# A gated mixture of experts in fp32 parts: token loads before the operand store, lighter first units, and another end for the last group

**Trace summary.** How to read it: one execution, slowest core, us unless ns; L and a number is a source line. 1 busy time by engine, 2 the same in 40 slices (tenths; PEclk the granted TensorE clock), 3 DMA queues, 4 the chain that set the end, 5 groups by cost and what they waited for, 6 DMA issues and landing times.

```text
span 2199.2 us, 27465 instructions
## 1 busy us (share of the span) xinstructions
PE 2173.5 (99%) x9528; PEld 1789.7 (81%) x9528; DVE 1442.0 (66%) x2358; ACT 1185.4 (54%) x2190; POOL 0.2 (0%) x4
## 2 busy tenths in 40 slices
PE   9989999999999999999999999999999999999998
PEld 6778888888888888888888888888888888888887
DVE  8767656666666656665766666665676666665555
ACT  6555555555555555555555555555555455555454
POOL 0000000000000000000000000000000000000000
PEclk9999999999999999999999999999999999999999
DMA  5344743465335733474445624473247434572200
GB/s 213 137 167 167 302 173 153 174 253 227 150 147 187 294 131 115 170 266 188 170 174 216 264 117 176 158 286 161 107 181 270 192 152 181 200 273 95 98 29 39
DMA packets 65643, 393.20 MB, mean 179 GB/s; under 512 B 7456, under 2 KB 7456, under 8 KB 52640
## 3 DMA queue, kind: packets, MB, share of 16 engines
q1 hardware_dynamic: 65360, 390.92, 46.5%
q10 hardware_dynamic: 144, 0.52, 0.1%
HBM read 263.49 MB, written 130.02 MB: 179 GB/s over the span
## 4 chain that ended last, share of the span: by engine, by line
PE 93%; DVE 4%; DMA 1%; issue 1%; ACT 1%; SPq 0%; DVEq 0%; ACTq 0%
PE gu_ps L310 20%; PE gu_ps L311 20%; PE gu_ps L312 20%; PE down_ps L319 11%; PE down_ps L320 11%; PE down_ps L321 11%; DVE work L550 1%; DMA stage<-w 1%; DVE out_acc L559 1%; DMA xop<-x_copy 0%; DVE split L474 0%; SPq L205 0%; DVE h L622 0%; DVE h L620 0%; DVE u L614 0%
## 5 line engine op out<-in xcount | busy, mean ns | idle before, releaser
L310 PE MATMUL gu_ps<-xop,w_hi 128*128 128x512 f32 x2016 | 787.8, 391 | 13.9 <-DVE u L601 10.5
L312 PE MATMUL gu_ps<-xop,w_hi 128*128 128x512 f32 x2016 | 785.4, 390 | 0.0
L311 PE MATMUL gu_ps<-xop,w_lo 128*128 128x512 f32 x2016 | 785.3, 390 | 0.0
L601 DVE TENSOR_TENSOR u<-p_sb,gu_ps 128x512 f32<-128x512 f32 x288 | 197.9, 687 | 662.6 <-PE gu_ps L312 662.3
L467 ACT ACTIVATE h<-gu_ps 128x512 f32<-128x512 f32 x288 | 172.3, 598 | 557.4 <-PE gu_ps L312 557.4
L310 PEld LDWEIGHTS gu_ps<-xop,w_hi 128*128 128x128 f32 x2016 | 378.8, 188 | 101.0 <-DVE u L601 13.5
L319 PE MATMUL down_ps<-h_hi,w_hi 128*128 128x512 f32 x1152 | 449.4, 390 | 3.7 <-DVE work L550 3.7
L320 PE MATMUL down_ps<-h_hi,w_lo 128*128 128x512 f32 x1152 | 448.5, 389 | 0.0
L321 PE MATMUL down_ps<-h_lo,w_hi 128*128 128x512 f32 x1152 | 448.3, 389 | 0.0
L312 PEld LDWEIGHTS gu_ps<-xop,w_hi 128*128 128x128 f32 x2016 | 378.9, 188 | 79.2
L311 PEld LDWEIGHTS gu_ps<-xop,w_lo 128*128 128x128 f32 x2016 | 379.0, 188 | 77.4
(11 more groups left out here) (32 smaller groups left out, 690.6 us busy)
## 6 DMA issues: line engine op xcount, KB each, us to landing
xop<-x_scratch SPq DMA_DIRECT2D x32, 3584.0 KB, 12.9
w_scratch<-split SPq DMA_DIRECT2D x128, 576.0 KB, 3.1
w_hi<-w_scratch SPq DMA_DIRECT2D x64, 576.0 KB, 4.9
w_lo<-w_scratch SPq DMA_DIRECT2D x64, 576.0 KB, 6.0
acc_scratch<-out_acc SPq DMA_DIRECT2D x32, 1024.0 KB, 4.6
out_acc<-acc_scratch SPq DMA_DIRECT2D x32, 1024.0 KB
stage<-w SPq DMA_DIRECT2D x72, 384.0 KB, 5.6
x_scratch<-xop SPq DMA_DIRECT2D x4, 3584.0 KB, 11.0
```

The costliest lines, as they stand in the source:

```text
L310: nc.tensor.matmul(out, w_hi[:, s, c], xop[:, x, b, 0], start=first, stop=False, skip_group_check=True)
L311: nc.tensor.matmul(out, w_lo[:, s, c], xop[:, x, b, 0], start=False, stop=False, skip_group_check=True)
L312: return nc.tensor.matmul(out, w_hi[:, s, c], xop[:, x, b, 1], start=False, stop=True, skip_group_check=True)
L601: nc.vector.tensor_tensor(u2[:, n % 2], p7_sb[:], gu_ps[:, BY, :], ALU.add).then_inc(u2_done, 1)
```

**Timings so far.**

| what | value |
|---|---|
| time, median of 3 runs | 2201.82 us (2201.17 to 2202.57) |
| the profiled execution's own time | 2201.03 us |
| its span in the profile | 2199.2 us |
| TensorE matmuls busy | 2173.5 us (99%) |
| VectorE busy | 1442.0 us (66%) |
| ScalarE busy | 1185.4 us (54%) |
| chain that ended last, TensorE's share | 93% |
| chain that ended last, VectorE's share | 4% |
| DMA moved | 393.20 MB, mean 179 GB/s |

**Reference program.**

```python
g = jnp.einsum('bsd,edf->ebsf', h, Wg)
u = jnp.einsum('bsd,edf->ebsf', h, Wu)
expert_outs = jnp.einsum('ebsf,efd->ebsd', jax.nn.silu(g) * u, Wd)
expert_output = jnp.einsum('be,ebsd->bsd', gating_probs, expert_outs)
shared = jnp.einsum('bsf,fd->bsd', jax.nn.silu(h @ Sg) * (h @ Su), Sd)
sg = shared_gate_prob[:, :, None]
out = x + (1.0 - sg) * expert_output + sg * shared
```

**Change tried.** In the first expert's groups the loads of the next pair's tokens are issued ahead of the operand store, which moves two units later. Operand sums, high parts and low parts of the second pair are spread differently over the first eight units, the high parts of the second slice's weight sums come after the first silu, and the coefficients are computed one unit later. In every group the second tile's scaling and addition follow those of the first in the same unit, where they came at the start and the end of the next unit. In the last group u is multiplied by the gate coefficients before h is made, the down products of the last unit are ordered anew, and the down sums are added to the accumulator unscaled, the second tile in two halves with a transfer each.

```diff
--- before.py
+++ after.py
@@ -130,6 +130,11 @@
         scaled_done = [sem(f"scaled_done{t}") for t in range(2)]
         acc_done = [sem(f"acc_done{t}") for t in range(2)]
 
+
+        u_scaled = [sem(f"u_scaled{t}") for t in range(2)]
+        last_down = sem("last_down")
+        last_acc = sem("last_acc")
+
         block = ctx.enter_context(nc.Block())
         SUMS = slice(0, 4 * P)
         RAWS = slice(4 * P, NOPER * P)
@@ -156,22 +161,22 @@
 
 
         SUM_ORDER = (T3, T1, T2, T4)
-        HI_ORDER = (T3, T1, T2, B11, T4, B21, B22)
-        LO_ORDER = (T3, T1, T2, T4, B11, B21, B22)
-        SUM_STEPS = (((T3, T1), (), (), (), (T2,), (T4,), (), ()), ((T3,), (), (), (T1,), (T2,), (T4,), (), ()))
-        HI_STEPS = (((), (T3,), (T1,), (), (), (T2, B11), (T4, B21), (B22,)),
-                    ((), (T3,), (), (), (T1,), (T2, B11), (T4, B21), (B22,)))
-        LO_STEPS = (((), (), (T3,), (T1,), (), (), (T2, T4, B11), (B21, B22)),
+        SUM_STEPS = (((), (), (T3,), (T1,), (), (T2,), (T4,), ()), ((), (T3,), (), (T1,), (T2,), (T4,), (), ()))
+        HI_STEPS = (((), (), (), (T3,), (T1,), (B11,), (T2, B21, B22), (T4,)),
+                    ((), (), (T3,), (), (T1,), (T2, B11), (T4, B21), (B22,)))
+        LO_STEPS = (((), (), (), (), (T3,), (T1,), (T2, B11, B21), (T4, B22)),
                     ((), (), (), (T3,), (T1,), (T2,), (T4, B11), (B21, B22)))
 
         HI_FIRST = (B11, T3, T1, T2, B21, T4, B22)
         LO_FIRST = (B11, T3, T2, B21, T1, T4, B22)
 
         def hi_count(g, o):
-            return NX * g + (HI_ORDER if g else HI_FIRST).index(o) + 1
+            order = sum(HI_STEPS[g > 1], ()) if g else HI_FIRST
+            return NX * g + order.index(o) + 1
 
         def lo_count(g, o):
-            return NX * g + (LO_ORDER if g else LO_FIRST).index(o) + 1
+            order = sum(LO_STEPS[g > 1], ()) if g else LO_FIRST
+            return NX * g + order.index(o) + 1
 
         def prep_units(k):
 
@@ -267,13 +272,12 @@
                 if n == 1:
                     store_x(0)
                 if n == 2:
-                    for g in range(2, NP):
-                        for t in range(2):
-                            sp.dma_start(x_copy[g - 2, t], x_dram[2 * g + t]).then_inc(tokens_copied, 16)
-                if 1 <= g < NP and f == 0:
+                    for j in range(2 * (NP - 2)):
+                        sp.dma_start(x_copy[j // 2, j % 2], x_dram[j + 4]).then_inc(tokens_copied, 16)
+                if 1 <= g < NP - 1 and f == 0:
+                    load_whole(g + 1)
+                if 1 <= g < NP and f == 2:
                     store_x(g)
-                    if g + 1 < NP:
-                        load_whole(g + 1)
                 if ("sum", n + 1) in prepared:
                     load_raw(prepared["sum", n + 1])
                 if ("hi", n - 1) in prepared:
@@ -290,6 +294,11 @@
                 if f == 3 and NG - NP < g <= NG:
                     tp = (g - 1) % NP
                     for t in range(2):
+                        if g == NG and t == 1:
+                            for d in range(K):
+                                sp.wait_ge(last_acc, d + 1)
+                                sp.dma_start(out_dram[2 * tp + t][:, d], out_acc[:, (g - 1) % 2, t, d]).then_inc(stored, 16)
+                            continue
                         sp.wait_ge(acc_done[t], g)
                         sp.dma_start(out_dram[2 * tp + t], out_acc[:, (g - 1) % 2, t]).then_inc(stored, 16)
                 if f == 4 and 2 <= g + 1 < NG:
@@ -299,7 +308,7 @@
                         sp.wait_ge(stored, 32 * (g + 1 - 2 - (NG - NP) + 1))
                         sp.dma_start(out_acc[:, (g + 1) % 2].rearrange("p t k n -> p (t k n)"),
                                      acc_scratch[(g + 1) % NP]).then_inc(acc_landed[(g + 1) % 2], 32)
-            sp.wait_ge(stored, 32 * NP)
+            sp.wait_ge(stored, 16 * (2 * NP - 1 + K))
 
         @block.tensor
         def _(pe):
@@ -335,7 +344,7 @@
             zeros = xop[:, 1, 0, 0]
             for i in range(WARM):
                 nc.tensor.matmul(gu_ps[:, (BY, BZ)[i % 2], :], zeros[:, :P], zeros, start=True, stop=True)
-            for n in range(NU + LAG):
+            for n in range(NU):
                 m = n - LAG
                 g, f = divmod(n, NF)
                 e = g // NP
@@ -381,6 +390,20 @@
                     token_wait(n, B22)
                     pe.wait_ge(u2_done, n + 1)
                     product(BY, S4, B22, n, False).then_inc(p_done[3], 1)
+
+            m = NU - 1
+            down_wait(0, m - 1)
+            down(0, 0, m - 1)
+            down(0, 1, m - 1).then_inc(d_done[0], 1)
+            down_wait(1, m - 1)
+            down(1, 0, m - 1)
+            down_wait(0, m)
+            down(0, 0, m)
+            down(0, 1, m).then_inc(d_done[0], 1)
+            down(1, 1, m - 1).then_inc(d_done[1], 1)
+            down_wait(1, m)
+            for d in range(K):
+                down(1, d, m).then_inc(last_down, 1)
 
         @block.scalar
         def _(act):
@@ -449,7 +472,6 @@
                     nc.scalar.copy(p7_sb[:], gu_ps[:, BV, :]).then_inc(p7_copied, 1)
                     if n == 0:
                         hi_raws(1)
-                        hi_sums(1)
                 if m >= 0:
                     round_h(0, m)
                     round_h(1, m)
@@ -458,6 +480,8 @@
                     if n >= 2:
                         act.wait_ge(hlo_done[0], n - 1)
                     nc.scalar.activation(h1[:, n % 2], gu_ps[:, BX, :], ACT.Silu).then_inc(s1_done, 1)
+                    if n == 0:
+                        hi_sums(1)
                     if ("hi", n) in prepared:
                         hi_raws(prepared["hi", n])
                         hi_sums(prepared["hi", n])
@@ -538,12 +562,23 @@
                 dve.wait_ge(hhi_done[t], m + 1)
                 minus(h_lo[:, m % 2, t], h[:, m % 2], h_hi[:, m % 2, t].bitcast(F32), hlo_done[t])
 
+            def coef_of(g, t):
+                return coef[:, (g // NP) * BATCH + (2 * (g % NP) + t) * BPB:][:, :BPB]
+
+            def scale_u(t, n):
+                u = (u1, u2[:, n % 2])[t]
+                c = coef_of(NG - 1, t)
+                c = bass.AP(c.tensor, c.offset, [c.ap[0], c.ap[1], [0, SEQ]])
+                u = u[:].rearrange("p (b n) -> p b n", b=BPB)
+                dve.wait_ge((u1_done, u2_done)[t], n + 1)
+                nc.vector.tensor_tensor(u, u, c, ALU.mult).then_inc(u_scaled[t], 1)
+
             def scale(t, m):
                 g = m // NF
                 dve.wait_ge(d_done[t], m + 1)
                 if g == 0:
                     dve.wait_ge(coef_ready, 1)
-                c = coef[:, (g // NP) * BATCH + (2 * (g % NP) + t) * BPB:][:, :BPB]
+                c = coef_of(g, t)
                 c = bass.AP(c.tensor, c.offset, [c.ap[0], [0, K], c.ap[1], [0, SEQ]])
                 if t == 1 or g > 0:
                     dve.wait_ge(acc_done[1 - t], g + t)
@@ -582,11 +617,8 @@
             sum_token(0, T4)
             for o in (T2, B21, T1, T4, B22):
                 lo_token(0, o)
-            for n in range(NU + LAG + 2):
+            for n in range(NU + 1):
                 g, f = divmod(n, NF)
-                last_of = n % NF == NF - 1
-                if n >= 3 and (n - 3) % NF == NF - 1:
-                    scale(1, n - 3)
                 if 0 < n < NF - 1:
                     weight_sums(n + 1)
                     lo_raws_first(n + 1)
@@ -607,6 +639,8 @@
                     scale(0, n - 2)
                 if 1 <= n <= NU:
                     rest_h(0, n - 1)
+                if NU - NF <= n < NU:
+                    scale_u(1, n)
                 if n < NU:
                     dve.wait_ge(p_done[4], n + 1)
                     if n > 0:
@@ -614,23 +648,37 @@
                     nc.vector.tensor_tensor(u1[:], p7_sb[:], gu_ps[:, BZ, :], ALU.add).then_inc(u1_done, 1)
                 if 1 <= n <= NU:
                     rest_h(1, n - 1)
+                if NU - NF <= n < NU:
+                    scale_u(0, n)
                 if n < NU:
                     dve.wait_ge(s1_done, n + 1)
                     dve.wait_ge(u1_done, n + 1)
+                    if n >= NU - NF:
+                        dve.wait_ge(u_scaled[0], n - NU + NF + 1)
                     nc.vector.tensor_tensor(h1[:, n % 2], u1[:], h1[:, n % 2], ALU.mult).then_inc(h_done[0], 1)
                     dve.wait_ge(s2_done, n + 1)
+                    if n >= NU - NF:
+                        dve.wait_ge(u_scaled[1], n - NU + NF + 1)
                     nc.vector.tensor_tensor(h2[:, n % 2], u2[:, n % 2], h2[:, n % 2], ALU.mult).then_inc(h_done[1], 1)
                 if n >= 2 and (n - 2) % NF == NF - 1:
                     accumulate(0, n - 2)
-                if n >= 3 and (n - 3) % NF == NF - 1:
-                    accumulate(1, n - 3)
+                    scale(1, n - 2)
+                    accumulate(1, n - 2)
                 if ("lo", n) in prepared:
```

(10 more changed lines are left out.)

**Estimate beforehand.** TensorE was taken to bound the kernel, so only its waits count. The terms -12.7 - 1.2 - 2.2 + 0.8 + 11.7 summed to -3.6 us, so 2198.2 us, between 2191.5 and 2203.0.

**Effect.** About level: a run takes 0.17% more time than it did.

| | before | changed |
|---|---|---|
| time, median of 20 runs | 2201.71 us | 2205.57 us |
| lowest to highest | 2200.52 to 2203.68 us | 2203.71 to 2207.18 us |
| ratio, 95% interval | | 1.0017 (1.0011 to 1.0023) |
| the profiled execution's own time | 2201.03 us | 2207.09 us |
| its span | 2199.2 us | 2205.3 us |

The changed kernel is 3.9 us slower; 3.6 us faster was forecast. Its 20 times lie at three levels: 3 from 2203.7 to 2203.9 us, 11 from 2205.3 to 2205.9 and 6 from 2207.0 to 2207.2.

The account below looks back on a forecast made before the run.

Parts of the forecast that it names:

- Token loads ahead of the store: VectorE's two stalls for tokens behind the 3.5 MB operand store go, with the slower matmuls after both: -12.7 us.
- Lighter first units: At startup, the lighter first units take about 1.2 us from the two small remaining waits for u.
- The second tile's addition ahead of the next u: At eight group ends with weight preparation, the 1.22 us addition delays the next unit by some 1.45 us: +11.7 us.
- the strongest way to slower: Eight longer waits, about 1.9 us each, bring slowed matmuls at 0.6 us apiece; startup and end gains fail: 2206.5 us.
- Slack at the other ends: Most group ends have slack for the moved addition; only one in four, with weight preparation, was charged for it.
- The first end inside the last group: Two more operations on VectorE at this group end cost about 0.8 us.
- The end: At the kernel's end, three scaling or adding steps go, but the last products wait about 1.2 us: net -2.2 us.

**Why the prediction was wrong.**

The prediction added five terms to -3.6 us; measured were +3.9 us. The main cause of the slowdown is the second tile's scaling and addition being moved into the same unit as the first tile's, which puts the addition in front of the next u, the VectorE operation that TensorE's next products wait for. Put into the kernel before by itself, that move made it 17.7 us slower (2219.67 us); taken out of the changed kernel, it made that 19.0 us faster (2186.57 us). All else in the change gains 15.4 us together.

1. **Token loads ahead of the store, -12.7 us: right in the sum.** Alone they took 13.6 us off the median and 12.6 us by the trace. The two waits of 7.4 and 7.2 us of VectorE, 3.3 and 5.7 us of TensorE, were transfers of 1 MB queued behind a store of 3.5 MB on one queue; the order of issue alone removed them. The split was not right: besides these 9.0 us of waits, 3.6 us were lost behind them, nearly all to slow matmuls: 1.8 us for each wait, where the prediction reckoned 0.6.
2. **Lighter first units, -1.2 us: right.** By the ninth unit the changed kernel is 1.0 us ahead.
3. **The second tile's addition ahead of the next u, 1.45 us at each of eight group ends (those with the low parts of a weight slice in the same unit), +11.7 us: right in the mechanism, wrong in the size. This is the step that failed.** Each u is late by 1.46 us, as forecast, and TensorE waits 2.0 us instead of 0.5. What the sum left out is what comes behind a wait of 2.0 us: some seven matmuls at 0.43 us instead of 0.23, a granted clock of 0.66 over 5 us (the lower level, 1.2 GHz, for most of them), behind four of the eight waits in the profiled execution. Each time that costs 1.6 us more. The prediction had seen it, as the strongest way to slower, but priced it at 0.6 us and kept it out of the sum. With the second tile late again the waits were back at 0.5 us and the clock stayed at 1.000 throughout, with nothing slow behind any of the eight ends. The price stood in the trace of the kernel before: TensorE's timeline at the first token wait (start us, duration us, idle before) has seven matmuls that take 0.43 us each, and a granted clock of 0.66 over the 5 us behind it:

```profile
88.86 0.69 PE L310 MATMUL gu_ps<-xop,w_hi 128*128 128x512 f32 x1 [3.27 <-DVE u L601]
89.35 0.63 PE L311 MATMUL gu_ps<-xop,w_lo 128*128 128x512 f32 x1
89.77 0.63 PE L312 MATMUL gu_ps<-xop,w_hi 128*128 128x512 f32 x1
...
92.33 0.43 PE L321 MATMUL down_ps<-h_lo,w_hi 128*128 128x512 f32 x1
92.61 0.40 PE L310 MATMUL gu_ps<-xop,w_hi 128*128 128x512 f32 x1
92.84 0.39 PE L311 MATMUL gu_ps<-xop,w_lo 128*128 128x512 f32 x1
```

The 0.6 us was only what stayed over once the distance of the late u had been counted. The profiled execution, with four slow stretches, took 2207.09 us and the executions lie 1.6 us apart at three levels, so the median fits three: 4.8 us that the sum lacked. The prediction's way to slower gave 2206.5 us, and that this is near the measured 2205.57 is luck: its eight stretches at 0.6 us make the same 4.8 us as three at 1.6, and it assumed that the gains at the startup and the end fail, which came, at 1.0 and 1.6 us. The Trainium skill, "TensorE: Matmul & The Clock Gate", section "Part 1: The HAM clock gate", says that with one or two busy cores on a die the engine's clock is either 1.2 or 2.4 GHz; the trace agrees, with steps of 0.43 and 0.23 us between matmuls.
4. **Slack at the other ends: right but for two, and not quite for the rest.** The same move also takes 1.3 us at the two group ends where the token loads used to be awaited. There a sum for the next pair's operands (0.6 us) also stands ahead of u, which comes 9.1 us after the last one, and TensorE waits 0.35 us at the first of them and 0.32 at the second, besides matmuls that start up again more slowly. At the 24 remaining ends outside the last group each u was 1.0 us late and the next one nearly in step; 0.7 us was lost there in all.
5. **The first end inside the last group, +0.8 us: measured 1.5.** The two multiplications of u by coefficients and the second tile's two operations all stand ahead of the next u, which comes 9.89 us after the last one.
6. **The end, -2.2 us: measured -1.6.** The chain was as forecast: the last products wait for the scaled u's h, and then only two half additions are left. The lines of the changed kernel's end (start us, duration us, idle before):

```profile
2197.91 0.50 PE L328 MATMUL down_ps<-h_hi,w_hi 128*128 128x512 f32 x1 [1.23 <-DVE h_lo L498]
...
2199.67 1.22 DVE L678 TENSOR_TENSOR out_acc<-out_acc,down_ps 128x1024 f32<-128x1024 f32 x1 [1.21 <-PE down_ps L330]
...
2200.96 1.37 DVE L681 TENSOR_TENSOR out_acc<-out_acc,down_ps 128x512 f32<-128x512 f32 x2
...
2201.21 0.39 PE L330 MATMUL down_ps<-h_lo,w_hi 128*128 128x512 f32 x1
2201.68 1.01 SPq L300 DMA_DIRECT2D out<-out_acc  x2
```

TensorE's last matmul ends 9.6 us after the last u's start where it was 8.1, 1.5 us later rather than the 1.2 assumed. From the end of the last addition (2202.33 us) to the end of the span there are 3.0 us, as many as behind the whole-tile store of before: a half tile's transfer ended no sooner behind its addition.

Together 4.8 + 1.3 + 0.7 + 0.7 + 0.6 = 8.1 us, against 7.5 us between -3.6 and +3.9. Of the difference 0.7 us is the kernel before, whose profiled execution, by which these terms are measured, was that much below its median. That the lower clock follows some of these waits is shown by the traces; what decides which of equal waits it follows was not tried and stays open.

**What to carry to other kernels.**

An engine at 66% busy can still be the one that TensorE waits for, in the few units where its jobs coincide: lay out each kind of unit by itself, and put work that nobody awaits (here the second tile's addition) behind the operation that the busiest engine needs next. Price a new wait of TensorE by what follows the waits already in the trace as well as by the wait itself, and read that price from TensorE's own timeline. And when one queue carries everything, issue what is needed soon before the large store that is not.

**What the runs had not been expected to show.**

- The same wait of 1.99 us had the lower clock behind it in four of eight cases in the changed kernel and in three of eight in the kernel before with the move alone, at different ends; where the eight waits were 0.5 us long, none had. In one of the cases six matmuls had run at the higher level again before the clock fell.
- Waiting on one's own last operation is not free on VectorE. An addition of 1.22 us is followed by an unrelated operation 1.14 us after its start, by a scaling that waits for it after 1.32 us; a scaling by its addition after 1.26 us. These waits make 0.3 of the 1.46 us. The Trainium skill, "VectorE: DVE Perf Modes", section "The DRAIN you can't avoid", reports for eight chained copies that a semaphore after each costs nothing extra; here an operation that waits for the one before it starts 0.1 to 0.2 us later than one that does not, and the measurement decides.
